# Gated attention with a mixture of experts: later W2 loads, a root on another engine, and shorter lags for the last exps

## What was changed

Of the W2 blocks two are loaded at once, six when the second gathered tile has landed; the ninth blocks of W1 and W2 are copied on chip by ScalarE. The small weights and the rows of ones are loaded from ScalarE's queue. z has a slot for each extra tile, ScalarE makes its first term and copies the turned extra tiles. The extra and the other tiles start 1.4 steps later, and the first three pair loads four steps later. The root of the last output's variance is taken on ScalarE, by halves, its table loaded ahead. The exps of the last four groups come 23, 22, 21 and 20 steps behind their scores, with what follows them.

```diff
+SHORTER = (0,) * 12 + (1, 2, 3, 4)
...
-W1_LAST_AT = -47.9
-SMALL_AT = 1.33
-ONES_AT = 3
-FFN_FIRST = 7.0
+W2_FIRST = 2
+W2_AT = 1.3
+NINTH_AT = 16.3
+SMALL_AT = -45.1
+ONES_AT = -45.09
+FFN_FIRST = 8.4
 EXTRA_PACE = 2.6
-STATIC_FIRST = 26.2
-FFN_PACE = 6.9
+STATIC_FIRST = 27.6
+FFN_PACE = 6.85
...
-PAIR_AT = (16, 17, 18)
+PAIR_AT = (20, 21, 22)
...
+def lag(n):
+    return LAG - SHORTER[n // 16]
...
-            at(n + LAG + EXP_OFF, "exp", n)
+            at(n + lag(n) + EXP_OFF, "exp", n)
...
+            late = lag(16 * grp) + 16 * grp
+            at(16 * grp + (15.5 if last else 16 if lag(16 * grp) < LAG else SPLIT_MAX), "split_max", grp)
+            at(16 * grp + (17.9 if last or lag(16 * grp) < LAG else TURN_MAX), "turn_max", grp)
+            at(late + 20, "copy_o", grp)
...
-            for e in range(EXP + 1):
-                sp.dma_start(w2_tab[:, e, :, :], w2[e % EXP].rearrange("(c p) n -> p c n", p=P)).then_inc(w2_loaded, 16)
+            for f in range(W2_FIRST):
+                load_w2(f)
...
+                elif kind == "load_w2":
+                    sp.wait_ge(tile_loaded[1], 16)
+                    for f in range(W2_FIRST, EXP):
+                        load_w2(f)
...
+                elif kind == "copy_ninth":
+                    act.wait_ge(expert_loaded, 16 * 2)
+                    a.activation(table[:, EXP * TW + T_W1:EXP * TW + T_W1 + FF], table[:, T_W1:T_W1 + FF],
+                                 ACT.Copy).then_inc(ninth_ready, 1)
+                    act.wait_ge(w2_loaded[EXP - 2], 16)
+                    a.activation(w2_sb[:, EXP * FF:(EXP + 1) * FF], w2_sb[:, 0:FF], ACT.Copy).then_inc(ninth_ready, 1)
...
+                elif kind == "norm_o" and s[1] == B - 1:
+                    for half in range(HALVES):
+                        c, n = tokens_of(("norm_o", B - 1, half))
+                        act.wait_ge(stats_o_ready, B + half)
+                        a.activation(std_o[:, c:c + n], mv_o[:, c:c + n, 1], ACT.Sqrt,
+                                     bias=eps[:, 0:1]).then_inc(std_o_ready, 1)
...
-                    dve.wait_ge(rstd_o_ready, b + 1)
+                    dve.wait_ge(std_o_ready, half + 1)
+                    link(v.reciprocal(rstd_o[:, c:c + n], std_o[:, c:c + n]))
...
-                    if f >= 2:
-                        dve.wait_ge(z_stored[f % 2], 16 * (f // 2))
-                    link(v.tensor_scalar(z[:, f % 2, :], table[:, o:o + D], of_edge[:, f:f + 1], None, ALU.mult))
+                    dve.wait_ge(z_biased, f + 1)
```

More of the change, by code:

```diff
@@ L126, in schedule @@
             at(n, "score", n)
-            at(n + LAG + EXP_OFF, "exp", n)
+            at(n + lag(n) + EXP_OFF, "exp", n)
             if n % 4 == 3 and n // 4 >= PV_STEPS - PV_TAIL:
-                at(n + LAG + PV_OFF, "pv", n // 4, 1)
+                at(n + lag(n) + PV_OFF, "pv", n // 4, 1)
             elif n % (4 * PV_GROUPS) == 4 * PV_GROUPS - 1:
-                at(n + LAG + PV_OFF, "pv", n // 4 - PV_GROUPS + 1, PV_GROUPS)
+                at(n + lag(n) + PV_OFF, "pv", n // 4 - PV_GROUPS + 1, PV_GROUPS)
         for grp in (2 * b, 2 * b + 1):
             last = grp == 2 * B - 1
[L134 to L138, removed]
+            late = lag(16 * grp) + 16 * grp
+            at(16 * grp + (15.5 if last else 16 if lag(16 * grp) < LAG else SPLIT_MAX), "split_max", grp)
+            at(16 * grp + (17.9 if last or lag(16 * grp) < LAG else TURN_MAX), "turn_max", grp)
+            at(late + 20, "copy_o", grp)
+            at(late + 22.2, "turn_o", grp)
+        late = 32 * b + lag(32 * b + 31)
+        at(late + NORM_O, "norm_o", b)
         for half in range(HALVES if b == B - 1 else 1):
-            at(32 * b + LAG + TURN_Z + 0.3 * half, "turn_z", b, half)
-            at(32 * b + LAG + PROJECT_O + 0.5 * half, "project_o", b, half)
+            at(late + TURN_Z + 0.3 * half, "turn_z", b, half)
+            at(late + PROJECT_O + 0.5 * half, "project_o", b, half)
             if b == B - 1:
-                at(32 * b + LAG + PROJECT_O + 1 + 0.5 * half, "finish", b, half)
+                at(late + PROJECT_O + 1 + 0.5 * half, "finish", b, half)
     for g in range(len(LN_GROUPS)):
@@ L147, in schedule @@
     at(ONES_AT, "ones")
-    at(W1_LAST_AT, "load_w1_last")
+    at(W2_AT, "load_w2")
+    at(NINTH_AT, "copy_ninth")
     at(SMALL_AT, "load_small")
@@ L151, in schedule @@
     at(BIAS_COPY_AT, "bias_copy")
+    at(16 * (2 * B - 1) + lag(NT * HEADS - 1) + 20.1, "load_sqrt")
     at(LAMBDA_AT, "lambda")
@@ L170, in schedule @@
         at(t, "hidden", f, 0)
+        at(t + DX - 1, "bias_z", f)
         at(t + DX, "down", f)
@@ L287, in gated_attention_moe @@
         rstd_o = sb("rstd_o", [P, C])
+        std_o = sb("std_o", [P, C])
+        eps = sb("eps", [P, 1])
+        warm = sb("warm", [P, 1])
         zT = sb("zT", [P, S])
@@ L316, in gated_attention_moe @@
         columns = sb("columns", [P, FT, 2], BF16)
-        z = sb("z", [P, 2, D])
+        z = oT[:, :, :].rearrange("p a n -> p (a n)").rearrange("p (f d) -> p f d", d=D)
         inverse = sb("inverse", [P, FT], I32)
@@ L370, in gated_attention_moe @@
         expert_loaded = sem("expert_loaded")
-        w2_loaded = sem("w2_loaded")
+        w2_loaded = [sem(f"w2_loaded{f}") for f in range(EXP)]
+        ninth_ready = sem("ninth_ready")
         shift_ready = sem("shift_ready")
@@ L412, in gated_attention_moe @@
         rstd_o_ready = sem("rstd_o_ready")
+        std_o_ready = sem("std_o_ready")
         zT_ready = sem("zT_ready")
@@ L427, in gated_attention_moe @@
         z_ready = sem("z_ready")
-        z_stored = [sem(f"z_stored{i}") for i in range(2)]
+        z_stored = sem("z_stored")
+        z_biased = sem("z_biased")
+        edges_ready = sem("edges_ready")
         y_init = [sem(f"y_init{i}") for i in range(YB)]
@@ L484, in _, with load_w2 @@
             w2_tab = w2_sb[:, :].rearrange("p (e c n) -> p e c n", c=FC, n=D)
-            for e in range(EXP + 1):
-                sp.dma_start(w2_tab[:, e, :, :], w2[e % EXP].rearrange("(c p) n -> p c n", p=P)).then_inc(w2_loaded, 16)
+            def load_w2(f):
+                e = (f + 2) % EXP
+                sp.dma_start(w2_tab[:, e, :, :], w2[e].rearrange("(c p) n -> p c n", p=P)).then_inc(w2_loaded[f], 16)
+            for f in range(W2_FIRST):
+                load_w2(f)
             def stack(queue, b, j):
@@ L532, in _ @@
                                  xn[:, C * b:C * b + C, :]).then_inc(xn_stored, 16)
[L533 to L537, removed]
                 elif kind == "turn_max":
@@ L550, in _ @@
                     sp.wait_ge(z_ready, f + 1)
-                    sp.dma_start(init_rows[EXP + P * f:EXP + P * (f + 1), :], z[:, f % 2, :]).then_inc(z_stored[f % 2], 16)
+                    sp.dma_start(init_rows[EXP + P * f:EXP + P * (f + 1), :], z[:, f, :]).then_inc(z_stored, 16)
                 elif kind == "load_pair":
@@ L555, in _ @@
                         sp.wait_ge(texp_ready, 1)
-                        sp.wait_ge(expert_loaded, 16 * 3)
+                        sp.wait_ge(ninth_ready, 1)
                         sp.wait_ge(table_ready, 1)
@@ L652, in _ @@
                                     ALU.subtract).then_inc(low_ready, 1)
-                elif kind == "norm_o":
+                elif kind == "norm_o" and s[1] < B - 1:
                     b = s[1]
@@ L664, in _ @@
                         pool.wait_ge(b2_stored, 16)
-                        for i in range(2):
-                            pool.wait_ge(z_stored[i], 16 * len(range(i, NX, 2)))
+                        pool.wait_ge(z_stored, 16 * NX)
                     if tile >= YB:
@@ L701, in _ @@
                     last.then_inc(qk_folded, 1)
+                elif kind == "load_small":
+                    act.dma_start(lams[:, 0, :], row(lq1).to_broadcast([P, HD])).then_inc(lam_dots, 16)
+                    act.dma_start(lams[:, 1, :], row(lq2).to_broadcast([P, HD])).then_inc(lam_dots, 16)
+                    act.dma_start(lams[:, 2, :], row(lk1).to_broadcast([P, HD])).then_inc(lam_dots, 16)
+                    act.dma_start(lams[:, 3, :], row(lk2).to_broadcast([P, HD])).then_inc(lam_dots, 16)
+                    act.dma_start(wv_sb[:, :], wv).then_inc(small_loaded, 16)
+                    act.dma_start(bv_sb[:, :], row(bv).to_broadcast([P, D])).then_inc(small_loaded, 16)
+                    act.dma_start(wo_sb[:, :], wo).then_inc(small_loaded, 16)
+                    act.dma_start(bo_sb[:, :], row(bo).to_broadcast([P, D])).then_inc(small_loaded, 16)
+                    act.dma_start(lnw_sb[:, :], ln_w.rearrange("(p a) -> p a", a=1)).then_inc(small_loaded, 16)
+                    act.dma_start(lnb_sb[:, :], ln_b.rearrange("(p a) -> p a", a=1)).then_inc(small_loaded, 16)
+                elif kind == "ones":
+                    act.wait_ge(dve_consts, 1)
+                    for slot_b in range(STK):
+                        act.dma_start(ks[MAX_ROW:KROWS, slot_b, :, :],
```

(65 more changed lines are left out.)

## What the kernel has to compute

```python
xn = layernorm(x)                                  # x: 8 x 512 x 128, f32
# attention: 8 heads of 16
scores = einsum('bhqd,bhkd->bhqk', q, k) / sqrt(HD)
attn = softmax(scores)
attn_out = attn @ v1 - lam * (attn @ v2)           # v1, v2: the halves of the heads
s = (0.2 * (layernorm(attn_out) * ln_w + ln_b)) @ Wo + bo
# experts: every token uses two neighbouring ones of 8, found from its own values
h = mod(int(xn[:, :2].sum(1)), 8); sel = [h, mod(h + 1, 8)]
f = sum over e in sel of 0.5 * (relu(xn @ W1[e] + b1[e]) @ W2[e] + b2[e])
out = x + s * silu(f)
```

## The kernel as it stood

| | before |
|---|---|
| median of 3 runs (lowest to highest) | 436.73 us (435.37 to 437.27) |
| profiled execution: time, span | 436.32 us, 434.5 us |
| busy: TensorE, VectorE, ScalarE, GpSimd | 89%, 70%, 60%, 35% |
| 256 maxima on VectorE, mean of one | 685 ns |
| 244 exps on ScalarE, mean of one | about 608 ns |

### Profiler output for the unedited kernel

The page is one execution under the profiler, slowest core; times in us unless marked ns, Lnnn a source line. Parts: engine busy times, 40 slices in busy tenths (PEclk is TensorE's granted clock), DMA queues, the critical chain, the costliest instruction groups (busy, mean ns, idle before and its releaser), DMA issues.

```text
span 434.5 us, 8381 instructions
## 1 busy us (share of the span) xinstructions
PE 388.5 (89%) x2575; PEld 246.0 (57%) x2576; DVE 302.1 (70%) x804; ACT 261.3 (60%) x647; POOL 153.9 (35%) x190
## 2 busy tenths in 40 slices
PE   4883979999999999999998999899999999999871
PEld 1341768556665666556665667655656666653321
DVE  6794998666777566767686658666686757667852
ACT  3660426566766666467676667566666776576760
POOL 6743202253236332443334421552542333300101
PEclk9996999999999999999999999999999999999995
DMA  7995372136404731253504540354244150206820
GB/s 257 331 294 156 91 258 46 27 116 172 135 14 143 209 130 25 74 162 80 194 11 145 159 132 14 129 149 153 65 139 162 20 199 12 86 9 202 268 97 24
DMA packets 37619, 55.28 MB, mean 127 GB/s; under 512 B 6757, under 2 KB 25686, under 8 KB 37576
## 3 DMA queue, kind: packets, MB, share of 16 engines
q1 hardware_dynamic: 33649, 47.83, 33.2%
q0 software_dynamic: 3296, 6.76, 7.6%
q10 hardware_dynamic: 630, 0.16, 0.2%
HBM read 16.12 MB, written 6.75 MB: 53 GB/s over the span
## 4 chain that ended last, share of the span: by engine, by line
PE 71%; DVE 8%; ACT 5%; issue 4%; DMA 4%; SPq 3%; POOL 2%; POOLq 0%; ACTq 0%; DVEq 0%
PE ring L1334 14%; PE pv_bank L1268 12%; PE ring L1352 12%; PE score L1230 12%; PE exp L1255 10%; PE ring L1192 3%; DVE neg_max L983 2%; SPq L513 2%; DMA qs<-max_rows 2%; PE ring L1276 2%; PE ring L1217 2%; PE ring L1294 1%; ACT hT L777 1%; PE ring L1316 1%; ACT xin L750 1%
## 5 line engine op out<-in xcount | busy, mean ns | idle before, releaser
L983 DVE TENSOR_REDUCE neg_max<-score 128x1 f32<-128x512 f32 x256 | 170.7, 685 | 66.8 <-PE score L1230 61.5
L1230 PE MATMUL score<-ks,qs 96*128 96x512 bf16 x256 | 98.5, 387 | 9.6 <-DVE neg_max L983 7.6
L1255 PE MATMUL exp<-qs,ks 99*128 99x512 bf16 x244 | 91.8, 380 | 4.7 <-ACT probs L750 2.1
L750 ACT ACTIVATE probs<-exp 128x512 f32<-128x512 f32 x124 | 72.9, 609 | 34.6 <-PE exp L1255 34.0
L750 ACT ACTIVATE xin<-exp 128x512 f32<-128x512 f32 x120 | 70.1, 607 | 37.0 <-PE exp L1255 36.5
L777 ACT ACTIVATE hT<-ring,pair 128x128 f32<-128x128 f32 x256 | 73.7, 379 | 30.7 <-PE ring L1334 21.7
L676 POOL DMA_INDIRECT y_rows<-y_sb,inverse x32 | 31.9, 998 | 135.2 <-DVE y_sb L1117 134.3
L1352 PEld LDWEIGHTS ring<-w_sb,hT 128*128 128x128 f32 x568 | 72.5, 191 | 11.0 <-issue 5.3
L1352 PE MATMUL ring<-w_sb,hT 128*128 (+1 forms) x568 | 76.1, 277 | 0.7 <-DVE max_rows L1003 0.7
L1334 PEld LDWEIGHTS ring<-xsT,pair 128*128 128x128 f32 x512 | 65.2, 191 | 13.5 <-issue 8.4
L1334 PE MATMUL ring<-xsT,pair 128*128 128x128 f32 x512 | 69.3, 278 | 1.2 <-issue 1.0
(11 more groups left out here) (187 smaller groups left out, 404.5 us busy)
## 6 DMA issues: line engine op xcount, KB each, us to landing
pair<-table SPq DMA_DIRECT2D x32, 580.0 KB
qs<-parts SPq DMA_DIRECT2D x42, 128.0 KB
ks<-parts SPq DMA_DIRECT2D x42, 128.0 KB
w_sb<-in_L_ffn_W_dram SPq DMA_DIRECT2D x9, 256.0 KB, 6.7
xin<-_attn_hidden_states_dram SPq DMA_DIRECT2D x8, 256.0 KB, 4.5
table<-in_L_ffn_W_dram SPq DMA_DIRECT2D x2, 1024.0 KB, 9.5
xn_rows<-xn SPq DMA_DIRECT2D x8, 256.0 KB, 3.1
table<-_attn_hidden_states_dram SPq DMA_DIRECT2D x8, 256.0 KB, 5.5
```

Source lines behind the costliest of these rows:

```text
L750: a.activation(prob(n), exp_banks[n][:, :], ACT.Exp, scale=SCALE).then_inc(exp_done, 1)
L983: v.tensor_reduce(neg_max[:, b % 2, col:col + 1], score_bank[n % 2][:, :], AX.X, ALU.max, negate=True).then_inc(max_taken, 1)
L1230: t.matmul(score_bank[n % 2][:, :], qs[0:MAX_ROW, b % STK, hh, c * P:(c + 1) * P], ks[0:MAX_ROW, b % STK, hh, :], start=True, stop=True).t ...
L1255: t.matmul(exp_banks[n][:, :], ks[0:KROWS, b % STK, hh, kc * P:(kc + 1) * P], qs[0:KROWS, b % STK, hh, :], start=True, stop=True).then_inc ...
```

## Expected

It took TensorE, busy nine tenths or more from about 66 to 400 us, as the bound, leaving only the two ends. -3.9 - 1.5 - 1.2 + 1.0 = -5.6 us gave 431.1 us, 80% range 427.5 to 435.

## Measured

New time over old: 0.9732, so faster.

The changed kernel takes 424.99 us (median of 9 runs, 422.61 to 427.08) against 436.6 us (10 runs) for the kernel before: a ratio of 0.9732, with a 95% interval of 0.9705 to 0.9759. That is 11.6 us less, twice the 5.6 us forecast and outside the range of 427.5 to 435 us. Its profiled execution took 424.98 us with a span of 423.0 us.

A forecast was written before the change was run, and what follows sets the result against it.

The forecast's parts named there:

- the W2 loads: Kernel start: with six W2 loads behind the gathers, the first gather waits only for its indices, 36.36 - 32.50 = 3.9 us saved.
- the pair loads and z: Before the first group's maxima: three pair loads holding the queue 3.33 us move behind, z needn't await its slot's store; 1.5 us saved.
- The forecast's rival: Early gain lost in first tiles' waits for late W2, moved exps cost 2 us or more in tail; about 438 us; slower 0.05.
- The time can only move at the two ends: TensorE busy nine tenths or more from about 66 to 400 us, no matmul removed; only the start and tail can change.
- The root: Tail, 2.83 us from first output statistics to first use of root: ScalarE root by halves leaves about 1.3 us, saving 1.2 us.
- The shorter lag: Tail: four exps moved before the last scores lengthen the wait for the last maxima; 1 us lost.

## Afterwards

### Why the forecast of 431.1 us was wrong, point by point

The direction was right; the gain was 11.6 us where 5.6 us had been forecast. Between the two profiled executions the 11.5 us of the span divide so: 6.2 us in front of the first exp; 3.3 us between it and score 192 (counted from 0 of the 256; the first whose exps come with a shorter lag); 3.7 us lost from there to the last score; 1.2 us gained from the last score to the last sum; 4.4 us gained behind the last sum.

- **The start of the kernel, forecast at 3.9 us for the W2 loads and 1.5 us for the pair loads and z: right, 6.2 us.** The gather is no longer held by the rows of xn that queue behind W2: it goes out at 32.80 us and not at 36.36 us. With all of W2 loaded first again the changed kernel took 430.31 us, and its first exp came at 65.2 us in place of 60.4 us. With the three pair loads in front of the first maxima again it took 432.34 us, with the first exp at 64.7 us. So the terms are not separate savings, as the forecast had them: they lie on one chain to the first exp, and either delay alone brings most of it back. The pair loads cost more than the 3.3 us of queue that the forecast read for them: with the reads of their expert numbers and a store of z between them they held the queue for 5.5 us, and TensorE, after idling 3 us for the maxima, ran at a granted clock of 0.80 over the next 16 us. The forecast's rival, early tiles that wait for their late W2, did not come: between 32 and 67 us TensorE has no wait for a W2 block. What the small weights on ScalarE's queue, z's slots and the later extra tiles give at the start was not measured by itself.
- **"The time can only move at the two ends": wrong.** A stretch in which TensorE looks nine tenths busy still had small waits, and it got 3.3 us shorter. Starting the 32 tiles that run beside the scores 1.4 steps later took 1.6 us out of scores 96 to 192 (144.8 to 143.2 us); with the old steps put back the stretch took 144.7 us, with the same two waits, 2.0 us in all, for a buffer in PSUM, where TensorE's products land, as before, and the kernel 429.7 us. The other 1.7 us, before score 96, fit the same cause: 1.0 us of waits for ScalarE's exps and 0.8 us in front of a tile's product fell to 0.2 us and none, and with the old steps they are 0.9 and 0.8 us again. But that run waits 1.6 us more there for a gathered tile, so its time in this half cannot be compared.
- **The root, forecast at 1.2 us as a shorter chain: the step that failed most.** The chain itself, from the copy of the last outputs to the last sum, got 0.24 us shorter in the profiled execution (7.02 to 6.78 us), because the projection then came last, at half clock (granted 0.53); at full clock, with the root alone moved, it took 6.27 us, 0.75 us less. What counted is that GpSimd's last work had come so late. Its closing drain, the instruction that ends its program, ended 8.5 us behind that work, at 434.3 us, and the program waited 4.4 us for it behind everything else; now GpSimd's work ends at about 402 us and its drain is hidden. With the root alone moved, the kernel before took 431.55 us in place of 436.25 us, 4.7 us less. And the changed kernel with a single GpSimd addition of 0.23 us at the end, which nobody reads, took 427.99 us, its drain ending 4.2 us behind SyncE's. The forecast read the chain of waits only to the last sum and never asked what fills the 6.5 us between it and the end of the span.
- **The shorter lag, forecast as a loss of 1 us: right in sign, and 3.0 us in size.** With 24 steps everywhere the changed kernel took 421.99 us (421.92 to 423.03). The forecast put the loss in exps moved in front of the last scores and in a longer wait for the last maxima; its own figures for the exps, four at 0.22 us and their products at 0.93 us, come to 1.8 us and not to 1. In fact three more exps stand between score 192 and the last score (66 against 63), but TensorE is busy there hardly longer (82.8 against 82.6 us), and the wait for the maxima in front of the last sixteen exps is 0.72 us against 0.22 us with the old lags, and at most 0.3 us in the four runs that keep the short lags and alter another part of the change. The time goes into waits between score 192 and the last score, a stretch that is 3.5 us longer (89.1 against 85.6 us): 2.4 us for one gathered tile, where the old lag has none, and 2.0 us for ScalarE's exps, where it has 0.2 us; the waits for VectorE's maxima fell from 1.9 to 0.2 us. Of this 0.4 us came back between the last score and the copy of the last outputs (17.9 against 18.3 us).

The main cause of the measured outcome is thus double: the order of the loads at the start, which brought the first exp 6.2 us forward, and the root taken off GpSimd, which took away 4.4 us of waiting for its closing drain. The dense stretch, where the tiles' later steps took waits away, added 3.3 us, and the shorter lags took 3.0 us back. Of the 5.9 us of span that the forecast missed, 3.5 us are the root with its drain (0.24 + 4.44 us measured, 1.2 us forecast), 3.3 us the dense stretch and 0.8 us the start; what is left takes 1.7 us off. That is the 3.7 us lost before the last score, less the 1.0 us gained between it and the copy of the last outputs, against the 1.0 us forecast for the lag; of this gain the trace with the old lags has 0.6 us too, so it is not the lag's alone.

### What to carry to other kernels

Read a profile to the end of the span, not to the last result: if time is left behind the last store, look for the engine that still has something to finish, and let an engine with a long close do its last work early. On a queue that issues in order, place each load by what stands behind it, and expect that removing several delays on one chain may pay only when all of them are gone. A schedule that brings producer and consumer nearer in order to shorten the tail can cost more, in waits in the stretch in front of it, than the tail gives back, as it did here: measure it alone.

### What the runs showed of the hardware

GpSimd's closing drain is 9.6 us long in the kernel before, 10.0 us in the changed one and 8.8 us in the changed kernel with a plain addition as GpSimd's last work. These lengths include the rest of GpSimd's last arithmetic: counted from the end of that, the drain ends 8.5 us later in all eight traces of this case (8.49 to 8.50 us), behind a power in seven of them and behind a plain addition in one. The closing drains of TensorE, VectorE and ScalarE end only 0.04 to 0.05 us behind the last instruction of their engine, and SyncE's takes 7 ns. What GpSimd does in the 8.5 us no run here shows. The Trainium skill, page "VectorE: DVE Perf Modes", section "The DRAIN you can't avoid", has the drains of a program's preamble and postamble at about 12 ns on all five engines. SyncE's drain here is near that and GpSimd's is far from it; whether the page means these drains no run here shows.

The load of ScalarE's square root table took 1.28 us, and the first use of the table began 0.01 us behind it; put in front of the last statistics it delayed nothing in the chain. The Trainium skill, page "ScalarE: Activation LUTs", section "What ACT_TABLE_LOAD costs", has about 1.28 us, as here, and 1.38 us more for a drain, which this trace does not show.

TensorE's clock fell in the tail of the changed kernel's profiled execution (granted 0.53 from 417 to 420 us, so 1.2 of 2.4 GHz for most of it), after TensorE had been busy for 1.3 of the 3 us in front of the projection. In the kernel before with the root alone moved it had been busy for 1.3 of 3 us there as well, and the clock stayed full. The eight matmuls of the projection took 2.08 us and 1.16 us, a difference of 0.9 us that is no part of the change.
